# A streamed graph propagation: one region of memory per partition, eight panels, and the fold inside the seventh

### What does this kernel compute?

```python
N, D, NU = 5120, 64, 2048
h = maximum(layernorm(x), 0)                       # x is 5120 x 64
u = par_u[0] * par_u[1] * (diag_u[:, None] * h[:NU] @ W_u) + h[:NU]
i = par_i[0] * par_i[1] * (diag_i[:, None] * h[NU:] @ W_i) + h[NU:]
e = concatenate([u, i])
h2 = adj @ (adj.T @ e)                             # adj is 5120 x 5120, float32
x = x + layernorm(h2) * ln_gamma + ln_beta + h
# A second layer follows. It passes on nothing but x unless an edge passes
# its pruning thresholds; the kernel reads from adj whether any can.
...
```

### What was edited?

The last panel of 256 columns becomes two of 128, so that there are eight panels. Units of loads in the last four panels become uneven: large at first, small at the end of the last. The core's own five blocks of the last four panels come as one load, in one unit of 1024 columns. The fold now stands within the seventh panel, which, like the eighth, is multiplied straight into the five banks; turning of a late panel's sums, the row products and the fold stand in front of a load's wait.

The matrix is also laid out anew in memory. Before, each of eight slabs held its panels one after the other, and a load of five blocks read one contiguous piece. Now there is one array of 128 rows, one for each partition, in which the pieces of all units stand in the order of their loads; a row has 827,904 bytes, of which 819,200 are read.

```diff
-PANELS = (1024, 1024, 1024, 1024, 512, 256, 256)
+PANELS = (1024, 1024, 1024, 1024, 512, 256, 128, 128)
 PANEL_AT = tuple(sum(PANELS[:n]) for n in range(len(PANELS)))
 
-CHUNK = (512, 512, 512, 512, 512, 256, 256)
+CHUNK = (512, 512, 512, 512, 512, 256, 128, 128)
...
+LATE_FIRSTS = ((OB, 3 * OB, 5 * OB, 7 * OB), (OB, 5 * OB), (OB, 5 * OB, 7 * OB), (OB, 4 * OB, 6 * OB, 36))
+
+
 def units():
 
-    out = [(0, 0, 2), (0, 2, 3)] + [(0, first, OB) for first in range(OB, NB, OB)]
+    out = [((0,), 0, 2), ((0,), 2, 3)] + [((0,), first, OB) for first in range(OB, NB, OB)]
     for panel in range(1, LATE):
-        out += [(panel, first, OB) for first in range(0, NB, OB)]
-
-    out += [(LATE, 0, OB), (LATE, OB, OB)] + [(panel, 0, OB) for panel in range(LATE + 1, len(PANELS))]
-    out += [(LATE, first, OB) for first in range(2 * OB, NB, OB)]
-    for panel in range(LATE + 1, len(PANELS)):
-        out += [(panel, first, OB) for first in range(OB, NB - OB, OB)]
-        out += [(panel, NB - OB, OB)] if panel < len(PANELS) - 1 else [(panel, NB - OB, 3), (panel, NB - 2, 2)]
...
+        out += [((panel,), first, OB) for first in range(0, NB, OB)]
+    out += [(tuple(range(LATE, len(PANELS))), 0, OB)]
+    for panel, firsts in enumerate(LATE_FIRSTS, LATE):
+        out += [((panel,), first, end - first) for first, end in zip(firsts, firsts[1:] + (NB,))]
     return out
...
+STREAM_AT = [sum(map(size_of, range(u))) for u in range(len(UNITS))]
+
+REGION = (6 * 2**17 + 2**15 + 2**13 + 2**9) // 4
+
+EDGE_AT = [(panel, OB) for panel in range(1, LATE)]
+ROWS_AT = {(panel, (2 + j) * OB): (2 * j, 2) for panel in range(1, LATE) for j in range(PANELS[panel - 1] // P // 2)}
+ROWS_AT.update({(LATE, (1 + 2 * j) * OB): (2 * j, 2) for j in range(PANELS[LATE - 1] // P // 2)})
+ROWS_AT.update({(LATE + 1, OB): (0, 2), (LATE + 1, 5 * OB): (2, 2)})
...
-        self.slab_v = [[i[f"slab{c}"][OWN * at:OWN * (at + cols)].rearrange("(p b n) -> p b n", p=P, b=OB)
-                        for at, cols in zip(PANEL_AT, PANELS)] for c in range(CORES)]
+        self.stream_v = i["stream"]
...
     def load_tile(sp, u):
-        panel, first, n = UNITS[u]
-        slot, _, nth, used = PLACES[u]
+        slot, at, nth, used = PLACES[u]
+        size = size_of(u)
 
         at_least(sp, tile_used, used)
-        slab, b = first // OB, first % OB
-        sp.dma_start(tile(u), o.slab_v[slab][panel][:, b:b + n, :]).then_inc(loaded[nth][slot], 16)
+
+        run = o.stream_v[:, STREAM_AT[u]:STREAM_AT[u] + size]
+        sp.dma_start(o.ring[slot][:, at:at + size], run).then_inc(loaded[nth][slot], 16)
...
-            if (panel, first) == COPY_ROWS_AT:
-
-                act.wait_ge(rows_done, LAST)
+                copy_edge(act, panels[0])
+            if first + n == NB and panels[0] == DIRECT - 1:
+
+                act.wait_ge(rows_done, DIRECT)
                 nc.scalar.activation(o.h2_t[:, 0:ROW_COLS], k.bank(ROW_BANKS[0], ROW_COLS), ACT.Copy).then_inc(h2_out, 1)
...
+    def direct_products(pe, panel):
+
+        pe.wait_ge(edge_read, panel + 1)
+        for b in range(OB):
+            for m in range(PANELS[panel] // P):
+                done = nc.tensor.matmul(k.bank(H2_BANKS[b], D), o.turned[panel][:, m, b * P:(b + 1) * P],
+                                        o.edge[panel % 2][:, m, :], start=False, stop=True, skip_group_check=True)
+            if panel == LAST:
+                done.then_inc(h2_done, 1)
...
+            if panel > LATE and first == OB:
+                turn_edge(pe, panel - 1)
+            if (panel, first) == (DIRECT, OB):
+                row_products(pe, DIRECT - 1, 0, 2)
+            if (panel, first) == (DIRECT, 5 * OB):
+                fold_rows(pe)
+            if (panel, first) == (LAST, OB):
+                direct_products(pe, DIRECT)
             pe.wait_ge(loaded[nth][slot], LOADED_AT[u])
             turn_own(pe, u)
...
-            products(pe, u)
+            done = products(pe, u, panel)
+            if len(panels) > 1:
+
+                turn_edge(pe, LATE - 1)
+                for late in panels[1:-1]:
+                    products(pe, u, late)
+
+                pe.wait_ge(own_copied, groups_before(len(PANELS)))
+                done = products(pe, u, LAST)
+            done.then_inc(tile_used, 1)
...
-            if (panel, first) == FOLD_AT:
-                fold_rows(pe)
 
     def tensor_stream(pe):
 
         pe.wait_ge(constants, 10)
         tensor_units(pe, range(len(UNITS)))
         turn_edge(pe, LAST)
-
-        pe.wait_ge(edge_read, len(PANELS))
-        for b in range(OB):
-            for m in range(PANELS[LAST] // P):
-                done = nc.tensor.matmul(k.bank(H2_BANKS[b], D), o.turned[LAST][:, m, b * P:(b + 1) * P],
-                                        o.edge[LAST % 2][:, m, :], start=False, stop=True, skip_group_check=True)
-            done.then_inc(h2_done, 1)
+        direct_products(pe, LAST)
...
-def by_panel(slab):
-
-    panels = [slab[:, at:at + cols].reshape(OB, P, cols) for at, cols in zip(PANEL_AT, PANELS)]
-    return np.concatenate([np.swapaxes(panel, 0, 1).reshape(-1) for panel in panels])
+def by_unit(slabs, first):
+
+    rows = np.concatenate([slabs[(first + c) % CORES] for c in range(CORES)])
+    out = []
+    for panels, block, n in UNITS:
+        at = PANEL_AT[panels[0]]
+        unit = rows[block * P:(block + n) * P, at:at + columns(panels)].reshape(n, P, -1)
+        out.append(np.swapaxes(unit, 0, 1).reshape(P, -1))
+
+    out.append(np.zeros((P, REGION - sum(unit.shape[1] for unit in out)), np.float32))
+    return np.concatenate(out, axis=1)
```

More of the change, by code:

```diff
@@ L46 @@
 LATE_AT = tuple((at - PANEL_AT[LATE]) // P for at in PANEL_AT)
+DIRECT = 6
 SLOTS = 5
@@ L52, with columns, size_of @@
 SMALL = 4 * D + NB + 4
+LATE_FIRSTS = ((OB, 3 * OB, 5 * OB, 7 * OB), (OB, 5 * OB), (OB, 5 * OB, 7 * OB), (OB, 4 * OB, 6 * OB, 36))
 def units():
-    out = [(0, 0, 2), (0, 2, 3)] + [(0, first, OB) for first in range(OB, NB, OB)]
+    out = [((0,), 0, 2), ((0,), 2, 3)] + [((0,), first, OB) for first in range(OB, NB, OB)]
     for panel in range(1, LATE):
-        out += [(panel, first, OB) for first in range(0, NB, OB)]
-    out += [(LATE, 0, OB), (LATE, OB, OB)] + [(panel, 0, OB) for panel in range(LATE + 1, len(PANELS))]
-    out += [(LATE, first, OB) for first in range(2 * OB, NB, OB)]
-    for panel in range(LATE + 1, len(PANELS)):
-        out += [(panel, first, OB) for first in range(OB, NB - OB, OB)]
-        out += [(panel, NB - OB, OB)] if panel < len(PANELS) - 1 else [(panel, NB - OB, 3), (panel, NB - 2, 2)]
-    return out
+        out += [((panel,), first, OB) for first in range(0, NB, OB)]
+    out += [(tuple(range(LATE, len(PANELS))), 0, OB)]
+    for panel, firsts in enumerate(LATE_FIRSTS, LATE):
+        out += [((panel,), first, end - first) for first, end in zip(firsts, firsts[1:] + (NB,))]
+    return out
+def columns(panels):
+    return sum(PANELS[panel] for panel in panels)
+def size_of(u):
+    panels, _, n = UNITS[u]
+    return n * columns(panels)
 def places():
     out, fill, at, nth, ends = [], 0, 0, 0, [0]
-    for u, (panel, _, n) in enumerate(UNITS):
-        size = n * PANELS[panel]
+    for u in range(len(UNITS)):
+        size = size_of(u)
         if at + size > TILE:
@@ L97 @@
 NTHS = 1 + max(nth for _, _, nth, _ in PLACES)
-PANEL_END = [max(u for u, unit in enumerate(UNITS) if unit[0] == panel) + 1 for panel in range(len(PANELS))]
-EDGE_AT = [(panel, OB) for panel in range(1, len(PANELS))]
-ROWS_AT = {(panel, (2 + j) * OB): (2 * j, 2) for panel in range(1, len(PANELS)) for j in range(PANELS[panel - 1] // P // 2)}
+PANEL_END = [max(u for u, unit in enumerate(UNITS) if panel in unit[0]) + 1 for panel in range(len(PANELS))]
+STREAM_AT = [sum(map(size_of, range(u))) for u in range(len(UNITS))]
[4 more added lines that the diff above has]
+ROWS_AT.update({(LATE + 1, OB): (0, 2), (LATE + 1, 5 * OB): (2, 2)})
 TOP_AT = (LATE, 5 * OB)
-COPY_ROWS_AT, FOLD_AT = (len(PANELS) - 1, 2 * OB), (len(PANELS) - 1, 4 * OB)
 CHUNKS = [(2 * BANK * c, 2 * BANK, 2 * (c % 4)) for c in range(N // (2 * BANK))]
@@ L1602, in __init__ @@
         self.turned += [turned[LATE % 2][:, at:at + cols // P, :] for at, cols in zip(LATE_AT[LATE:], PANELS[LATE:])]
-        self.greatest_of = self.turned[:LATE] + [turned[LATE % 2][:]]
+        self.late_turned = turned[LATE % 2]
+        self.greatest_of = self.turned[:LATE] + [self.late_turned[:]]
         self.emb = m.new("own_emb", [P, NB, D])
@@ L1652, in own_rows @@
     x1_ready, eps_set, gamma_ready = k.sem("own_x1_ready"), k.sem("own_eps_set"), k.sem("own_gamma_ready")
-    PANEL_BANK = (2, 4, 2, 5, 4, 5, 2)
+    PANEL_BANK = (2, 4, 2, 5, 4, 5, 2, 7)
     HT_BANKS, HW_BANK, EDGE_BANK, TURN_BANKS = (4, 5), 3, 3, (6, 7)
     ROW_BANKS, TOP_BANK = (0, 1), EDGE_BANK
-    H2_BANKS = (4, 5, 6, 7, 0)
+    H2_BANKS = (4, 5, 6, 0, 1)
     ROW_COLS = OWN // len(ROW_BANKS)
     LAST = len(PANELS) - 1
+    LATE_GROUPS = sum(PANELS[LATE:]) // BANK
```

(73 more changed lines are left out.)

### Where does the old version spend its time?

The page is one execution under the profiler, slowest core; times in us unless marked ns, Lnnn a source line. Parts: engine busy times, 40 slices in busy tenths (PEclk is TensorE's granted clock), DMA queues, the critical chain, the costliest instruction groups (busy, mean ns, idle before and its releaser), DMA issues.

```text
span 335.7 us, 3360 instructions; the slowest of 8 cores (333.5 to 335.7 us)
## 1 busy us (share of the span) xinstructions
PE 271.2 (81%) x1431; PEld 128.0 (38%) x1431; DVE 73.8 (22%) x146; ACT 43.2 (13%) x98; POOL 5.5 (2%) x21
## 2 busy tenths in 40 slices
PE   0259999898899875859996685999769598999993
PEld 0144445343534221244332222633222145546673
DVE  0652666745107000000330000006000001600003
ACT  1033111210510000034000001600000044000002
POOL 2000000000000000000000000000000000000003
PEclk9997999997999998969999979799979799999998
DMA  7999999999999999999999999999999999999940
GB/s 176 306 335 325 341 343 322 339 310 350 329 327 337 336 337 322 339 342 329 339 327 344 347 344 332 329 349 320 347 334 333 320 347 333 332 330 335 339 171 23
DMA packets 8657, 106.73 MB, mean 318 GB/s; under 512 B 960, under 2 KB 1088, under 8 KB 3264
## 3 DMA queue, kind: packets, MB, share of 16 engines
q1 hardware_dynamic: 8496, 106.33, 95.2%
q10 hardware_dynamic: 144, 0.16, 0.1%
HBM read 106.32 MB, written 0.16 MB: 317 GB/s over the span
## 4 chain that ended last, share of the span: by engine, by line
PE 48%; DMA 41%; DVE 5%; ACT 4%; issue 1%; POOL 1%; POOLq 0%; DVEq 0%; ACTq 0%; SPq 0%
DMA own_ring<-slab 38%; PE ps L1944 34%; PE ps L1931 7%; PE ps L1921 3%; ACT own_turned L1740 3%; DMA own_x_and_small<-x_and_small 3%; PE ps L1972 1%; PE ps L1958 1%; DVE own_h L1827 1%; DVE own_emb L1829 1%; POOL own_h_inv L1728 1%; ACT own_wide L1748 0%; PE ps L1912 0%; PE ps L1961 0%; PE ps L1985 0%
## 5 line engine op out<-in xcount | busy, mean ns | idle before, releaser
L1944 PE MATMUL ps<-own_ring,own_emb 128*64 128x512 f32 (+1 forms) x880 | 194.7, 582 | 30.7 <-DMA own_ring<-slab 25.3
L1944 PEld LDWEIGHTS ps<-own_ring,own_emb 128*64 128x64 f32 x880 | 67.4, 141 | 136.8 <-issue 91.8
L1931 PE MATMUL ps<-own_ident,own_ring 128*128 128x128 f32 x200 | 34.6, 325 | 27.8 <-DMA own_ring<-slab 20.1
L1797 DVE COPY own_edge<-ps 128x512 f32<-128x512 f32 (+2 forms) x7 | 3.8, 540 | 200.0 <-PE ps L1958 174.9
L1931 PEld LDWEIGHTS ps<-own_ident,own_ring 128*128 128x128 f32 x200 | 25.8, 163 | 40.0 <-issue 16.8
L1740 ACT ACTIVATE own_turned<-ps 128x512 f32<-128x512 f32 (+1 forms) x55 | 28.8, 558 | 28.6 <-PE ps L1931 28.3
L1748 ACT ACTIVATE own_wide<-ps 128x512 f32<-128x512 f32 (+1 forms) x7 | 3.8, 538 | 201.3 <-PE ps L1944 201.3
L1849 DVE TENSOR_REDUCE own_greatest<-own_turned 128x1 f32<-128x5120 f32 x5 | 27.4, 5479 | 5.4 <-ACT own_turned L1740 5.4
L1972 PE MATMUL ps<-own_turned,own_edge 128*64 128x320 f32 x152 | 26.5, 434 | 0.0
L1972 PEld LDWEIGHTS ps<-own_turned,own_edge 128*64 128x64 f32 x152 | 12.8, 137 | 12.6 <-issue 8.4
L1921 PEld LDWEIGHTS ps<-own_x_and_small,own_h_t 64*128 64x128 f32 x80 | 9.5, 187 | 6.8 <-issue 6.8
(11 more groups left out here) (49 smaller groups left out, 51.0 us busy)
## 6 DMA issues: line engine op xcount, KB each, us to landing
own_ring<-slab SPq DMA_DIRECT2D x31, 2560.0 KB, 31.1
own_ring<-slab SPq DMA_DIRECT2D x8, 1280.0 KB, 31.9
own_ring<-slab SPq DMA_DIRECT2D x15, 640.0 KB, 27.8
own_ring<-slab SPq DMA_DIRECT2D x1, 1536.0 KB, 16.5
own_x_and_small<-x_and_small SPq DMA_DIRECT2D x1, 1430.0 KB, 9.7
own_ring<-slab SPq DMA_DIRECT2D x1, 1024.0 KB, 11.8
own_ring<-slab SPq DMA_DIRECT2D x1, 384.0 KB, 23.3
own_ring<-slab SPq DMA_DIRECT2D x1, 256.0 KB, 19.5
```

What stands on the lines that cost most here:

```text
L1931: done = nc.tensor.transpose(k.bank(TURN_BANKS[n % 2], P, m * P), tile(u)[:, at, c:c + P], o.ident[:])
L1944: done = nc.tensor.matmul(k.bank(PANEL_BANK[panel], cols, rows=slice(D * half, D * half + D)), o.emb[:, b, :], tile(u)[:, at, q * cols:(q ...
```

### What were the times without the change?

| what | value |
|---|---|
| time, median of 3 runs | 337.54 us (337.15 to 338.26) |
| the profiled execution: time; span of its slowest core | 337.47 us; 335.7 us |
| spans of the 8 cores | 333.5 to 335.7 us |
| granted TensorE clock, by core | 0.948 to 0.965 |
| TensorE (PE) busy | 271.2 us, 81% |
| its weight loads (PEld) busy | 128.0 us, 38% |
| VectorE (DVE), ScalarE (ACT), GpSimd (POOL) busy | 73.8, 43.2, 5.5 us |
| moved by DMA | 106.73 MB, mean 318 GB/s |
| chain that ended last | PE 48%, DMA 41%, DVE 5%, ACT 4% |

### Did it help?

Slower: a run takes 1.3% more time than it did.

The changed kernel takes 341.8 us (340.34 to 343.87, 4 runs), the kernel before 337.35 us (336.76 to 338.26, 4 runs): a ratio of 1.0133, interval 1.0093 to 1.0174, so 4.45 us slower. 333.6 us had been predicted, with a range up to 341.5.

The account below looks back on a forecast made before the run. The prediction took the kernel as a stream of loads, the last products closely following the last landing. 7 to 8 us off that landing against +3.6 us on TensorE left about 4 us of gain: 333.6 us, range 326.5 to 341.5.

Parts of the forecast that it names:

- The stream's gain: Loads: better rate and engines finishing closer together take 7 to 8 us off the last landing of some 326 us.
- engines that finish closer together: End of the loads: the 16 DMA engines, which do not finish together, would finish closer together; no size of its own.
- the first half: Loads: each partition reading its own region front to back brings about 340 rather than 333 GB/s on average.
- larger late loads: Loads of the late panels: their larger size was counted towards the better rate; no size of its own.
- The second half of that step: End of the kernel: the last panel's products follow the last landing closely, so 7 to 8 us counts as gain.
- TensorE's side: TensorE behind the loads: short products and the extra panel, less a shorter tail, cost +3.6 us in sum.
- products of half the width: Last 256 columns: 140 short products at 0.07 us take about 9.8 us where 70 took 7.5, +2.3 us.
- ten more direct products and one more copy and turn: Panel moved ahead: about 10 direct products (1.2 us) and one more edge copy and turn (about 1.0 us).
- a shorter tail: Tail: smaller edge copy, two turns instead of four, half the direct products before the first square; about 0.9 us less.
- The rival that was written down: Loads and TensorE: rate and uneven finish unchanged, short products and extra panel fall behind, about 341 us; slower 0.28.

### Why was the prediction wrong?

**The main cause.** The change loses in two separate places, and neither part gains on balance. Its layout lowers the load rate: put alone into the kernel before, it made that kernel 1.25% slower (340.93 against 336.86 us on one chip). There the loads alone are late: the last product that reads a load ended 1.0 us behind a core's last landing, in the kernel before 1.1. The rest of the change loads coarsely near the end and puts an eighth panel into TensorE's chain, so that TensorE falls behind the loads: with the old layout restored the changed kernel was still 1.25% slower (334.71 against 330.93 us on another chip), and its last product ended 6.8 us behind the last landing. With seven panels, fine late loads, the own blocks in two loads and the old layout together the loss was gone (ratio 1.002, interval 0.9992 to 1.0047). The changed kernel itself measured 1.0133 in the result. On the chip on which the layout alone cost 4.07 us it measured 1.0214, or 6.42 us, which leaves 2.35 us for the rest, less than the 3.78 us on the other chip. That loads which end later hide some of TensorE's lateness would explain this; it is not shown.

**The stream's gain: the step that failed.** The prediction took 7 to 8 us off the last landing, from a rate of 340 rather than 333 GB/s and engines that finish closer together. No row supported the first half: better slices in a jumping row of GB/s are no sign that a layout would hold the rate there. In the pair of profiles the rate went from 334.0 to 335.1 GB/s and the last landing from 325.0 to 324.2 us, 0.8 us. The loads' mean end (when a core's DMA engines have on average moved their last bytes) went from 322.5 to 321.0 us, 1.5 us; the last landing lies 2.5 us behind it before and 3.2 after, so the engines finish no closer together. On one chip, the contiguous layout ran at 343.1 GB/s and three kernels with the 128 regions at 339.2 to 339.9. The Trainium skill, "DMA: Bandwidth & Descriptors", section "Latency and other measured facts", tells of row pitches at large powers of two that lower the rate, and advises a padded pitch or contiguous tiles. The pitch here, 827,904 bytes, is no power of two, and the loss was about 1%; the contiguous pieces did better here. The larger late loads may have helped the stream a little: with the layout alone the loads' mean end was 325.3 us, and with the whole change on the same chip 323.4, in one profile each.

**The second half of that step.** Even the earlier landing did not reach the end. The prediction treated the last landing as what sets the end and TensorE as something that follows it closely, although it read from its own rows that TensorE has no idle left there: on the slowest core of the kernel before 0.84 us in the 16 us up to 326. On core 0 it is nearly saturated for all of the last four panels:

```profile
268.79 1.09 PE L1931 MATMUL ps<-own_ident,own_ring 128*128 128x128 f32 x8
...
320.07 1.51 PE L1944 MATMUL ps<-own_ring,own_emb 128*64 128x256 f32 x10 [0.66 <-DMA own_ring<-slab]
...
322.77 3.67 PE L1944 MATMUL ps<-own_ring,own_emb 128*64 128x256 f32 x30
```

From the first late transpose at 268.79 us to the last product at about 326.4 these are some 57.6 us, with only 0.66 us of waiting for a load. The time from the loads' mean end to the end of the span grew from 12.0 to 17.7 us with the change, which took the 1.5 us and 4.2 us of mean span more.

**TensorE's side: near in sum, by luck.** +3.6 us was forecast: 2.3 for products of half the width, 2.2 for ten more direct products and one more copy and turn, less 0.9 for a shorter tail. The 70 products of the last panel have weight loads 3.90 us long in sum, 0.056 each and not the estimated 0.07: half the columns cost half the time, 140 x 0.056 = 7.8 us for 70 x 0.107 = 7.5, so 0.3 us and not 2.3. (The Trainium skill, "TensorE: Matmul & The Clock Gate", section "Back-to-back issue gap", gives about 81 ns as the sustained spacing at 128 columns and 56 ns for the isolated one; the trace of this stream shows 56.) What costs is the extra panel's serial step: 330.29 - 327.86 = 2.43 us between the last product of panel seven and the first of panel eight, against 2.2 forecast. The tail, from the last product to the last scaling, shrank from about 5.6 to 5.0 us, 0.6 where 0.9 was forecast. The forecast's own terms thus measure about 2.1 us together. That all but the layout cost 3.78 us, close to the 3.6, is luck: the short products were priced 2 us too high, and what the sum did not hold, the coarse loads above all as far as the traces show, made up for it. Undoing the eighth panel in a kernel with fine loads brought 1.6 us (336.37 to 334.74), not clear of the spread of the runs.

**What was left out: the size of the late loads.** The prediction counted "larger late loads" as a gain for the stream. A load of 20 blocks lets TensorE start only when all of it has landed, and then with 40 products at once. Core 6 after, and core 3 below it, waits in brackets:

```profile
307.27 7.37 PE L1967 MATMUL ps<-own_ring,own_emb 128*64 128x256 f32 x40 [2.92 <-DMA own_ring<-stream]
```

```profile
307.27 4.54 PE L1967 MATMUL ps<-own_ring,own_emb 128*64 128x256 f32 x40 [0.88 <-DMA own_ring<-stream]
```

On core 6 the granted clock was 0.81 and then 0.85 in the two stretches of 10 us from 300 us on, which hold the wait and these products; on core 3 it was 1.00 in both. Both cores began them at 307.27 us, and core 6 ended 2.7 us later, the slowest, at 342.1 us. Of the other six cores only core 7 had such slow ones (6.21 us). Loads of five blocks in place of the coarse ones gained 0.8 us in the kernel with seven panels and nothing that could be told in the kernel with eight; neither is clear of the spread. The one clear gain is that of fine loads and seven panels together, with the own blocks in two loads and the new layout: 3.0 us, from 343.75 to 340.76.

**The rival that was written down** had the rate and the uneven finish unchanged and TensorE, with 140 short products and the extra panel, falling behind the loads: about 341 us. The kernel measured 341.8, and TensorE's lateness is what the profile after shows; the rival had been given too little weight. Its mechanism was only half right, though: the short products cost 0.3 us more and not 2.3, the coarse loads were not in it, and the layout does cost load rate.

**Open.** In the profile after the rate is not lower than in the profile before, though in runs on one chip the layout alone costs 1.25% and in runs on another the rate is about 1% lower with it. The record does not say on which chip or chips the two profiles were taken. Whether the loss depends on the chip or on where the arrays come to lie was not tried. Nor is the mechanism by which 128 separate regions are read more slowly shown; the rate is.

### What carries over to other kernels?

A part of the kernel in which the loads and an engine are both near full is priced by both: a gain on one is lost unless the other has slack there, and the idle time in that stretch, not over the whole span, says whether it has. Cutting the last piece finer shortens the tail only by what that piece's own steps take; if each piece brings a serial step (copy, turn, copy, multiply), that step is paid once more on the engine that ends last. And a change of several parts is best split on the chip, first the part that is expected to gain, alone: here the layout alone would have told at once.

### What did the runs show of the hardware that was not expected?

- The kernel before took 330.93 us on one chip and 336.86 to 337.66 on others, a spread of 2%, as much as the change under study (1.3% and 2.1%). The seven-panel kernels with regions loaded at 339 to 340 GB/s on the first and at 331 GB/s on another.
- At 128 columns and weights of 64 columns the products kept half the spacing of those at 256 (0.056 against 0.107 us), while products with weights of 128 columns stood 1.19 / 10 = 0.119 us apart although they have 64 columns only: it is not the columns that set the pace there, and the wider weights are the likely reason.
- A wait of TensorE for a load in the middle of its work could cost more than the wait: 2.92 us of idling was followed by 40 products that took 2.8 us longer (7.37 us) than on a core that had waited 0.88 us (4.54 us), with the granted clock at 0.81 and 0.85 in place of 1.00. A wait of 1.40 us was followed by slow products too (6.21 us), while on other cores, in other runs, waits of 1.43 and 1.48 us were followed by 4.54 us.
